# Row moves between routing and slot steps: one burst per branch, or single transfers asked for as the steps go by

### What does this kernel compute?

```python
def _fff(x, nw, nb, w1, b1, w2, b2, act):
    node = jnp.zeros(x.shape[:2], dtype=jnp.int32)
    for _ in range(DEPTH):                                   # 8
        logit = jnp.einsum('bsd,bsd->bs', x, nw[node]) + nb[node]
        node = 2 * node + 1 + (logit > 0).astype(jnp.int32)
    leaf = node - NN                                         # one of 256
    h = act(jnp.einsum('bsd,bsdl->bsl', x, w1[leaf]) + b1[leaf])
    return jnp.einsum('bsl,bsld->bsd', h, w2[leaf]) + b2[leaf]
...
q = _fff(xn, q_...); k = _fff(xn, k_...); v = _fff(xn, v_...)   # relu
att = softmax(q @ k.T / sqrt(D));  y = xn + att @ v
return y + _fff(y, f_...)                                       # gelu
```

### Which lines change?

GpSimd's moves are asked for one at a time. The 32 scatters of q wait for routing groups, up to three for each, from group 12 to group 23 (counted from 0). The other 128 moves, scatters of k and v and gathers of q and k, wait for finished slot steps: two or three for each of the 48 steps, in that order. With one branch (f) nothing changes.

```diff
-            def scatter(m):
+            def keys_of_rows(m):
                 pool.wait_ge(s["oc_ready"], 2 * NG * (m + 1))
...
                 pool.wait_ge(s["pos_ready"], m + 1)
+
+            def scatter(m, t):
+                if t == 0:
+                    keys_of_rows(m)
+                nc.gpsimd.indirect_dma_start(rows_dram[m], bass.IndirectOffsetOnAxis(ap=pos[:, m, t:t + 1], axis=0),
+                                             rows[:, t, :], None).then_inc(scattered[m], 16)
+
+            def gather(m, t):
+                if t == 0:
+                    if m == 0:
+                        pool.wait_ge(s["chunk_ready"], 2 * n_mod)
+                    for half in range(2):
+                        pool.wait_ge(s[f"y_out{half}"], 16 * SGROUPS // 4 * (m + 1))
+                nc.gpsimd.indirect_dma_start(modules[m][1][:, t, :], None, out_dram[m],
+                                             bass.IndirectOffsetOnAxis(ap=pos[:, m, t:t + 1], axis=0)).then_inc(gathered[m], 16)
+
+            def after_group(g):
+                if g < n_groups:
+                    pool.wait_ge(s["oc_done"], g + 1)
+
+            def after_step(q):
+                if q > 0:
+                    pool.wait_ge(s["y_ready"], q)
+
+            if n_mod == 1:
                 for t in range(NT):
...
+                    scatter(0, t)
+            else:
                 for t in range(NT):
...
-            for m in range(n_mod):
-                scatter(m)
-            for m in range(n_mod - 1):
-                gather(m)
+                    after_group(NG + 4 + t * 3 // 8)
+                    scatter(0, t)
+                moved = [(scatter, m) for m in range(1, n_mod)] + [(gather, m) for m in range(n_mod - 1)]
+                for n, (move, m) in enumerate(moved):
+                    for t in range(NT):
+                        after_step((NT * n + t) * n_steps // (NT * len(moved)))
+                        move(m, t)
```

More of the change, by code:

```diff
@@ L1243, in scatter @@
                 pool.wait_ge(s["pos_ready"], m + 1)
-                for t in range(NT):
[L1245 to L1252, removed]
-                for t in range(NT):
-                    nc.gpsimd.indirect_dma_start(modules[m][1][:, t, :], None, out_dram[m],
-                                                 bass.IndirectOffsetOnAxis(ap=pos[:, m, t:t + 1], axis=0)).then_inc(gathered[m], 16)
```

### What does the profiler show before the change?

How to read it: one execution, slowest core, us unless ns; L and a number is a source line. 1 busy time by engine, 2 the same in 40 slices (tenths; PEclk the granted TensorE clock), 3 DMA queues, 4 the chain that set the end, 5 groups by cost and what they waited for, 6 DMA issues and landing times. The chain is left out here.

```text
span 4548.5 us, 193033 instructions
## 1 busy us (share of the span) xinstructions
PE 3976.9 (87%) x73440; PEld 3313.4 (73%) x73441; DVE 3489.3 (77%) x6491; ACT 3343.1 (73%) x6195; POOL 2757.1 (61%) x3194
## 2 busy tenths in 40 slices
PE   7999845656556899999999999999999999999998
PEld 4555424544435788888888888888888888888886
DVE  6888352223336799999999999999999999999994
ACT  4777423333324799889998999899998999899995
POOL 3333252332235677777776777677776777677772
PEclk9999877777777999999999999999999999999999
DMA  4000322421211111121112111121112211121111
GB/s 159 1 0 0 81 86 100 149 75 63 91 42 50 46 44 51 40 71 47 44 47 61 50 50 44 45 68 45 47 48 58 55 45 44 44 68 48 47 44 39
DMA packets 141379, 254.22 MB, mean 56 GB/s; under 512 B 33984, under 2 KB 56640, under 8 KB 136640
## 3 DMA queue, kind: packets, MB, share of 16 engines
q1 hardware_dynamic: 133088, 235.11, 17.9%
q0 software_dynamic: 8192, 17.84, 1.3%
HBM read 70.38 MB, written 44.04 MB: 25 GB/s over the span
## 5 line engine op out<-in xcount | busy, mean ns | idle before, releaser
L2723 POOL TENSOR_TENSOR d_rc<-d_rc,d_rs 128x512 f32<-128x512 f32 x768 | 967.6, 1282 | 314.2 <-DVE d_rs L2806 277.3
L2733 POOL TENSOR_TENSOR d_rc<-d_rc,d_inv 128x1024 f32<-128x1024 f32 x384 | 723.1, 1904 | 127.7 <-DVE d_inv L2827 127.7
L2540 ACT ACTIVATE d_sq<-d_pair 128x512 f32<-128x512 f32 x768 | 454.3, 592 | 237.6 <-DVE d_rs L2806 141.8
L2293 PE MATMUL d_pair<-d_W_high,d_xs_high 128*128 128x512 f32 x1152 | 523.7, 455 | 96.7 <-issue 41.4
L2806 DVE TENSOR_TENSOR d_rc<-d_pair,d_rot 128x512 f32<-128x512 f32 x768 | 525.1, 684 | 15.4 <-ACT d_sq L2540 8.8
L2806 DVE TENSOR_TENSOR d_rs<-d_pair,d_rot 128x512 f32<-128x512 f32 x768 | 523.2, 681 | 0.0
L2293 PE MATMUL d_pair<-d_W_low,d_xs_high 128*128 128x512 f32 x1152 | 462.3, 401 | 1.2 <-issue 1.2
L2293 PE MATMUL d_pair<-d_W_high,d_xs_low 128*128 128x512 f32 x1152 | 461.2, 400 | 0.0
L2816 DVE TENSOR_REDUCE d_ss<-d_sq 128x16 f32<-128x1024 f32 x384 | 448.3, 1209 | 0.0
L2834 DVE TENSOR_REDUCE d_mx<-d_pair 128x16 f32<-128x1024 f32 x192 | 235.0, 1224 | 217.4 <-PE d_pair L2379 217.4
L2440 PEld LDWEIGHTS d_pair<-d_OT,d_Wo 128*128 128x128 f32 x3072 | 373.5, 192 | 18.5 <-issue 1.5
(11 more groups left out here) (404 smaller groups left out, 10362.6 us busy)
## 6 DMA issues: line engine op xcount, KB each, us to landing
d_VW<-d_V SPq DMA_DIRECT2D x768, 128.0 KB, 2.4
d_VW<-d_V SPq DMA_DIRECT2D x576, 64.0 KB, 2.0
leaf_rows<-a_zeros SPq DMA_DIRECT2D x12, 1152.0 KB, 14.6
q_xrow<-leaf_rows SPq DMA_DIRECT2D x24, 576.0 KB
leaf_out<-q_yrow SPq DMA_DIRECT2D x24, 512.0 KB, 2.6
d_W_whole<-Wqkv_dram SPq DMA_DIRECT2D x7, 1536.0 KB, 6.5
f_xrow<-leaf_rows SPq DMA_DIRECT2D x8, 576.0 KB, 3.6
b_table<-q_w_dram SPq DMA_DIRECT2D x4, 1024.0 KB, 7.9
```

The costliest lines, as they stand in the source:

```text
L2293: mm = nc.tensor.matmul(target, x_part[:, t.par, :], w_part[:, c, :], start=n == 0, stop=n == 2)
L2540: nc.scalar.activation(sq[:, half, 512 * j:512 * j + 512], ps[:, j, :], ACT.Square).then_inc(s[f"s{qk}{j}_ready"], 1)
L2723: nc.gpsimd.tensor_tensor(own[:, :, a, :], own[:, :, a, :], other[:, :, 1 - a, :], ALU.add).then_inc(s[f"add{qk}_ready"], 1)
L2733: nc.gpsimd.tensor_tensor(heads(rc[:, t.par, half, :]), heads(rc[:, t.par, half, :]), inv[:, t.par, half, :].unsqueeze(2).to_broadcast([12 ...
```

### What were the times without the change?

| what | value |
|---|---|
| median of 3 timed runs | 4560.43 us (4554.09 to 4564.13) |
| span of the profiled execution | 4548.5 us |
| PE busy | 3976.9 us (87%) |
| VectorE (DVE) busy | 3489.3 us (77%) |
| ScalarE (ACT) busy | 3343.1 us (73%) |
| GpSimd (POOL) busy | 2757.1 us (61%) |
| first q scatter to last store of v's results | 583.9 to 994.2 us |

### What did the forecast say?

Bursts of 32 indirect transfers asked for by GpSimd were taken to bound the kernel between 584 and 994 us. Their 155 us would shrink to 80, 75 gained, taken as 70: 4490 us, between 4400 and 4580.

### What happened to the run time?

Change in run time: -2.6%.

The kernel takes 4446.0 us with the change (4437.77 to 4449.62, four runs) against 4562.28 us before (4554.09 to 4566.64, four runs). The ratio is 0.9742, with a 95% interval of 0.973 to 0.9754: 116 us faster.

What follows compares the result with a forecast made beforehand.

Steps and rivals of the forecast that it cites:

- Where the kernel is bound: Between 584 and 994 us: bursts of 32 indirect transfers asked for by GpSimd bound the kernel, not TensorE or data.
- the 155 us that it put on the five bursts: Three scatter and two gather bursts, each losing some 31 us of 40, together about 155 us on the path.
- That spread moves are cheaper than a burst: Engines don't slow at once when a burst begins, so single moves should cost less than their share of a burst.
- What is left of the loss: Stalls remaining once moves are spread over groups and steps: 80 us instead of 155, so 75 us gained, taken as 70.
- 260 us of undisturbed work: Routing and steps without the bursts' loss, estimated as 410 us less the 155.
- the 80 us of stalls that should remain: Some ten us of moves run free, then one recovery of about five us: 16 times 5 for 200 us of asking.
- That a stalled pipeline must hold back the next move: With moves waiting for groups and steps, a pipeline that stalls delays the next request; a reason for gain, no size given.
- Five bursts of equal weight: Each of the three scatter and two gather bursts was taken to lose some 31 us of its 40.
- The way to the slower side: Recoveries of about five us in each of 48 steps and 12 groups, 300 us instead of 155: 4620 us; slower 0.20.

### Why was the prediction right, and which term was mis-sized?

**The main cause.** While GpSimd asks for indirect transfers back to back, one of 128 rows every 1.25 us, the other engines nearly stop, and the change breaks these runs up. Three runs show it. With the change kept but the 32 moves of each branch that wait for steps asked for in one run, the time was 4546.07 us against 4550.74 us before: nothing left of the 116 us. With the old bursts left where they were and only a pause of two short fills after each move of four of the five (moves 1.62 us apart, nothing waiting for a step), it was 4418.36 us, a ratio of 0.9707. With a quarter of the gathers' bytes it was 4559.81 us against 4561.24 us, so the amount of data isn't what starves the engines. Whether GpSimd's asking itself does it, or the handling of as many rows by the DMA engines, no run separates: every kernel timed here moves the same number of rows.

**Where the kernel is bound: right.** The prediction said that bursts of asking, not TensorE or data, bound the stretch between routing and attention, and that it counts in full towards the end. The stretch from q's first scatter to the last store fell from 410.3 to 301.3 us, 109.0 us; the span fell by 106.4 us. Of the 155 us that it put on the five bursts, pauses in four of them took away 140.6 us (410.3 to 269.7 us).

**That spread moves are cheaper than a burst: right.** In the two gathers' stretches PE went from 1.7 and 1.9 matmul records per us to 6.7 and 6.3.

**What is left of the loss: mis-sized.** The prediction took 4490 us, a gain of 70 us; the gain was 116 us. It worked with 260 us of undisturbed work, and that fits: with the pauses, and q's scatter still in one burst, the stretch took 269.7 us (586.5 to 856.2). The term that failed is the 80 us of stalls that should remain, 16 recoveries of five us, argued from too little quiet between the moves of a step. By the same 260 us the change leaves about 41 us (301.3 less 260, an estimate). The 16 does not follow from its own figures either: 200 us of asking in runs of some ten us are 20 runs, which would be 100 us and still farther off. Far less quiet than thought is enough: 0.37 us more from move to move (1.62 instead of 1.25 us) removes nearly all of the stalling, and in the change GpSimd waits some 1.8 us, at times 3.6 us, between runs of two to five moves.

**That a stalled pipeline must hold back the next move: not needed.** The prediction counted this among the reasons for a gain. Pauses without it gained more than the change did (a ratio of 0.9707 against 0.9742).

**Five bursts of equal weight: not quite.** The prediction put 31 us on each, from the two gathers. The kernel before stalled most in v's scatters, with 0.7 matmul records per us (26 in 40 us; the row gives the stretch in us, busy time and records of PE, PEld, DVE, ACT and POOL, then granted clock, share of the DMA engines and GB/s):

```profile
688.00:728.00 40.00, 6.46 (x26) 4.90 (x26) 1.77 (x8) 1.66 (x3) 30.49 (x32) 0.50 0.16 57
```

The first burst, q's scatters, weighs little. With q's scatters back in one burst and the other moves spread, the kernel took 4458.49 us, a ratio of 0.9796 against the change's 0.9742. So spreading that burst is worth some 0.5% by the ratios, and 11.7 us of the stretch in the traces (313.0 against 301.3 us), where spreading the other four took 97.3 us off it (410.3 to 313.0 us). The parts don't simply add up: with q's scatters spread and the other moves in runs of 32, the ratio was 0.9994.

**The way to the slower side** (a recovery of five us in every step, 4620 us) didn't come: VectorE's longest wait at the weight copy fell from 37.3 to 5.8 us. Length of run is what brings the loss back: with runs of eight moves the kernel took 4516.36 us, against 4550.74 us before.

### What carries over to other kernels?

If GpSimd asks for many indirect transfers while other engines run a tight pipeline, look at those engines during the burst: waits with no releaser on several at once and few records are the sign, even if the DMA engines are far from full (28% busy during k's gathers before, with PE at 1.9 records per us). Break the run up, first with a short pause after each transfer, and measure two lengths of it: here one short fill gained 0.3% and two gained 2.9%. Tying the transfers to steps of the pipeline works too if each step gets only two or three of them; in runs of eight most of the gain was lost, in runs of 32 all of it.

### What did the runs show of the hardware?

- The starving sets in within a narrow range of pace. In q's gathers, at one move of 128 rows per 1.25 us, PE showed 1.7 records per us, with one short fill between the moves, at 1.34 us, 2.0, and with two, at 1.62 us, 8.5. No pace between the last two was tried, and the second fill also waits for the first.
- It grows with the run: with runs of two to five moves VectorE's weight copy waited 5.8 us at most, with runs of eight 9.3 us, with runs of 32 at fixed steps 40.7 us.
- It also costs TensorE's clock: over q's gather burst before, the granted clock was 0.62 in the mean, so partly at 1.2 and partly at 2.4 GHz; in the same gather with pauses it was 1.00, 2.4 GHz throughout. With runs of eight, the eight matmul records of a step's second layer took 1.16 us in the running pipeline and 2.08 us some nine us later, after PE had stood:

```profile
728.81 1.16 PE L1093 MATMUL q_ps_y<-b_table,q_hm 128*128 x8
...
738.08 2.08 PE L1093 MATMUL q_ps_y<-b_table,q_hm 128*128 x8
```

- The Trainium skill, page "SBUF — State Buffer", section "SBUF: two separate sides", warns of the opposite direction: VectorE's SBUF-to-SBUF float copies can keep GpSimd from writing a transfer's descriptors. Here the gathers of the kernel after took 938 to 996 ns each beside such copies (the weights, from SBUF to SBUF), so GpSimd wasn't held up to any extent that these rows show; it was the others that stood.
- Open: what the engines lack meanwhile. In q's gather burst of the kernel before, PE's matmuls of one group come one by one with pauses that show no releaser, as these rows of its timeline have it:

```profile
816.01 0.57 PE L1078 MATMUL q_ps_hid<-q_xT,q_W 128*128 128x128 f32 x1 [0.76 <-issue]
...
818.84 0.59 PE L1078 MATMUL q_ps_hid<-q_xT,q_W 128*128 128x128 f32 x2 [1.73 <-issue]
...
820.23 0.37 PE L1078 MATMUL q_ps_hid<-q_xT,q_W 128*128 128x128 f32 x1 [0.80 <-issue]
```

VectorE and ScalarE show such waits too. That speaks for something all engines share, but no run separated what it is. A late fetch of instructions is not to be seen: the profile lists none of its packets from 800 to 880 us, over q's gather burst and the recovery after it.
